# The rotary attention of a two-layer graph kernel, with a new order of work on every engine

### Which function is being tuned?

```python
h = _rmsnorm(x, ln1_w)
q = (h @ wq.T).reshape(Bx, Tx, NH, HD).transpose(0, 2, 1, 3)     # NH = 4, HD = 32
k = (h @ wk.T).reshape(Bx, Tx, NKV, HD).transpose(0, 2, 1, 3)    # NKV = 2
v = (h @ wv.T).reshape(Bx, Tx, NKV, HD).transpose(0, 2, 1, 3)
q = q * cos + _rotate_half(q) * sin
k = k * cos + _rotate_half(k) * sin
scores = jnp.einsum('bhtd,bhsd->bhts', q, k) / jnp.sqrt(jnp.float32(HD))
# causal mask, softmax, product with v, product with wo, added to x
# then: rmsnorm (ln2_w), router logits, the two best of 8 experts, and the experts
```

### What was edited?

The shared function becomes two. `edge_attention` is the old function with `rope` taken as false, written out. `rope_attention` is the rotary form with a new order:

- The input of group g+2 is turned right behind the last score of step g, and evacuated and split in step g, one step ahead of its projection.
- On VectorE the sums under the roots of both norms are finished (`front_stats`, `row_stats`); GpSimd only takes the power. Before, GpSimd ran four operations for each.
- The eight sends of a group are spread between GpSimd's other work (1, 1, 2, 2 and 2, the last two in the next step), where they were 3, 3 and 2 at the end of the units. They lag one more step.
- Routing moves a step later: positions and places of group g-3 instead of g-2. The pipeline drains in three more calls of the step, with what is out of range left out, where it was a straight list.

```diff
 # VectorE
+            def front_stats(g):
+                layer_norm_stats(v, sg, x_sb, g, stats, mv)
+                if has(g - 1):
+                    v.wait_ge(sg["base"], g)
+                v.wait_ge(sg["mean_var"], g + 1)
+                v.tensor_scalar(rstd[:, 0, :], mv[:, 1, :], LN_EPS, None, ALU.add).then_inc(sg["spread"], 1)
+                v.wait_ge(sg["spread"], rise(g, 0, 2))
+                v.scalar_tensor_tensor(rstd[:, 1, :], rstd[:, 0, :], RMS_EPS, mv[:, 1, :], ALU.mult, ALU.add).then_inc(sg["spread"], 1)
...
             def step(g, par):
-                for u in range(U):
-                    unit(g, par, u)
-                    if has(g + 1):
-                        if u == DVE_Q:
-                            front_q(g + 1, 1 - par)
-                        if u == DVE_K:
-                            front_k(g + 1)
...
+                if has(g - 2):
+                    add_back(g - 2)
+                    v.wait_ge(sg["added"], g - 1)
+                if has(g):
+                    greatest(g, 0)
+                if has(g + 2):
+                    front_stats(g + 2)
+                if has(g - 2):
+                    row_stats(g - 2)
+                if has(g + 1):
+                    rotate(g + 1, 0)
+
+                if has(g):
+                    greatest(g, 1)
+                if has(g - 3):
+                    place(g - 3, 1 - par)
+                if has(g + 1):
+                    rotate(g + 1, 1)
...
 # TensorE
+                    if has(g):
+                        score(g, par, u)
+                    if u == 0 and has(g - 3):
+                        positions(g - 3, 1 - par)
+                    if u == 3 and has(g + 2):
+                        transpose_in(g + 2)
+                    if u >= 1 and has(g):
+                        turn(g, u - 1)
...
+                    if u < 2 and has(g + 1):
+                        project(g + 1, 1 - par, 2 * u)
+                        project(g + 1, 1 - par, 2 * u + 1)
...
 # ScalarE, from the third unit on
+                if has(g):
+                    evacuate_turned(g, 1)
+                    exponent(g, 2)
+                if has(g + 2):
+                    norm(g + 2)
+                if has(g + 1):
+                    values(g + 1, 1 - par)
+                    q_head(g + 1, 1 - par)
+
+                if has(g - 1):
+                    y_in(g - 1)
+                if has(g + 2):
+                    evacuate_in(g + 2, par)
...
 # GpSimd
-            def scales(g):
-                if rope and has(g - 1):
-                    p.wait_ge(sg["base"], g)
-                if rope:
-                    double_norm_scale(p, sg, g, mv, rstd, c, c["rms_eps"])
...
+            def scale(g):
+                p.wait_ge(sg["spread"], rise(g, 1, 2))
+                p.tensor_tensor(rstd[:, :, :], rstd[:, :, :], c["minus_half"][:, 0:2 * GB].rearrange("p (n b) -> p n b", n=2),
+                                ALU.pow).then_inc(sg["rstd"], 1)
...
             def step(g, par):
+                if has(g - 4):
+                    send(g - 4, 6, 8)
+                if has(g + 2):
+                    scale(g + 2)
+                if has(g - 2):
+                    row_scale(g - 2)
+
+                if has(g + 1):
+                    rotated(g + 1, 0)
+                    rest(g + 1, 1 - par, 0)
+                if has(g - 3):
+                    send(g - 3, 0, 1)
+
+                if has(g + 1):
+                    rotated(g + 1, 1)
+                if has(g - 3):
+                    send(g - 3, 1, 2)
+                if has(g + 1):
+                    rest(g + 1, 1 - par, 1)
+                if has(g - 3):
+                    send(g - 3, 2, 4)
+
+                if has(g + 2):
+                    split_in(g + 2, par)
+                if has(g - 3):
+                    send(g - 3, 4, 6)
```

More of the change, by code:

```diff
@@ new lines, in edge_attention, with parity @@
+        ctx.push(clear_behind(nc, sg))
+        block = ctx.enter_context(nc.Block())
+        sent = [io['soft']['f1_sent0'], io['soft']['f1_sent1']]
+        fronts = {n: sg['r_' + n] for n in ('stats', 'pairs', 'squared', 'mean_var')}
+        RANK = 4
+        def parity(r, par, per):
+            return r * (per // 2) + (0 if par == 0 else -(per // 2))
+        first, both = ([io['soft'][f'a0_{n}{par}'] for par in range(2)] for n in ('first', 'both'))
+        loads = [(proj_raw, io['proj0']), (w_v, io['w_v0']), (w_o, io['w_o0'])]
@@ new lines, in edge_attention, with turned @@
+        loads += [(w_edge, io['w_edge'])]
+        RSTD = 2
+        SCALE = float(np.float32(1.0 / np.sqrt(np.float32(HD))))
+        PE_PLAN = [[('front', 0)], [], [('front', 1)], [], [('front', 2), ('back', 0)], [], [('in', 0), ('back', 1)], []]
+        ACT_Q, ACT_K, ACT_V, ACT_Y, ACT_IN = (1, 3, 5, 5, 7)
+        DVE_Q, DVE_K, DVE_MASK, DVE_NORM, DVE_ADD, DVE_HALF = (1, 3, 6, 5, 7, 7)
+        def turned(eng, g, u):
+            if reached(g, u, U):
+                eng.wait_ge(sg['pT_a'], rise(g, u, U))
@@ new lines, in edge_attention, with _, load, blocks @@
+        KB = 16 * H
+        @block.sync
+        def _(s):
+            for dst, src in loads:
+                s.dma_start(dst[:, :], src).then_inc(sg['weights'], 16)
+            def load(g, par):
+                if has(g - 2):
+                    s.wait_ge(sg['masked'], g - 1)
+                if reached(g, -U - 1, U):
+                    s.wait_ge(sg['scores'], rise(g, -U - 1, U))
+                s.dma_start(adj[:, par, :, :], io['adj'][bass.ds(GB * g, GB), :, :].rearrange('b n m -> n b m')).then_inc(sg['input'], 16)
+            def blocks(g, par):
+                s.wait_ge(sg['k_hi'], g + 1)
+                s.wait_ge(sg['k_lo'], g + 1)
+                if reached(g, -U - 1, U):
+                    s.wait_ge(sg['s_out'], rise(g, -U - 1, U))
+                if not has(g - 2):
+                    s.wait_ge(sg['zeroed_v'], 1)
+                    s.wait_ge(sg['zeroed_p'], g + 1)
+                if has(g - 1):
+                    s.wait_ge(sg['kb'], rise(g - 1, KB - 1, KB))
+                for h in range(H):
+                    rows = slice(HD * h, HD * h + HD)
+                    s.dma_start(f(k_blocks[rows, par, :, h, :, :]), f(k_split[rows, :, :]).rearrange('p s (b n) -> p s b n', b=GB)).then_inc(sg['kb'], 16)
+            def step(g, par):
+                if has(g + 1):
+                    s.wait_ge(sg['input'], rise(g, 15, 16))
+                    load(g + 1, 1 - par)
+                    blocks(g + 1, 1 - par)
+            load(0, 0)
+            blocks(0, 0)
+            over_groups(s, step)
@@ new lines, in _, with scales, split_in, gain @@
+        @block.gpsimd
+        def _(p):
+            def scales(g):
+                p.wait_ge(sg['mean_var'], g + 1)
+                p.tensor_tensor(rstd[:, 0, :], mv[:, 1, :], c['ln_eps'][:, 0:GB], ALU.add).then_inc(sg['rstd_step'], 1)
+                p.wait_ge(sg['rstd_step'], rise(g, 0, RSTD))
+                p.tensor_tensor(rstd[:, 0, :], rstd[:, 0, :], c['minus_half'][:, 0:GB], ALU.pow).then_inc(sg['rstd_step'], 1)
+            def split_in(g, par):
+                p.wait_ge(sg['xc'], g + 1)
+                p.wait_ge(sg['xc_hi'], g + 1)
+                p.tensor_tensor(xc_lo[:, par, :], xc[:, par, :], f(xc_hi[:, par, :]), ALU.subtract).then_inc(sg['xc_lo'], 1)
+            def gain(g, k):
+                par = g % 2
+                if k == 1:
+                    p.wait_ge(first[par], 16 * GB * (g // 2 + 1))
+                for b in range(GB):
+                    at = (GB * g + b) * 2 + k
+                    p.indirect_dma_start(x_sb[:, GB * g + b, :], None, io['results0'], bass.IndirectOffsetOnAxis(ap=c['slot_at'][:, at:at + 1], axis=0), compute_op=ALU.add).then_inc((first, both)[k][par], 16)
+            def step(g, par):
+                for u in range(U):
+                    if g + 3 < NG and u == 2:
+                        gain(g + 3, 0)
+                    if g + 3 < NG and u == 5:
+                        gain(g + 3, 1)
+                    if has(g + 1) and u == 0:
+                        split_in(g + 1, 1 - par)
+                    if has(g + 2) and u == 3:
+                        scales(g + 2)
+            for g in range(2):
+                gain(g, 0)
+            for g in range(2):
+                gain(g, 1)
+            scales(0)
+            split_in(0, 0)
+            p.memset(f(k_blocks[:, 0, 1, :, :, :]), 0.0).then_inc(sg['zeroed_p'], 1)
+            p.memset(f(k_blocks[:, 1, :, :, :, :]), 0.0).then_inc(sg['zeroed_p'], 1)
+            scales(1)
+            gain(2, 0)
+            gain(2, 1)
+            for g in range(NG):
+                step(g, g % 2)
@@ new lines, in rope_attention, with sb @@
+def rope_attention(nc, io, x_sb, x2_sb, c):
+    H = 4
+    HD = D // H
+    U = GB
+    NPROJ, VH = 4, 2
+    KB = 16 * H
+    RANK = 4
+    SCALE = float(np.float32(1.0 / np.sqrt(np.float32(HD))))
+    with ExitStack() as ctx:
```

(123 more changed lines are left out.)

800 lines of the change are left out of this document (445 added, 355 removed).

### What does the profiler show before the change?

One profiled execution on the slowest core, in us unless ns is written; L12 is line 12 of the kernel. 1 busy time (PEld: TensorE's weight loads), 2 busy tenths in 40 slices (PEclk: granted clock), 3 DMA queues, 4 the chain that ended last, 5 costly groups with the idle time before them and its releaser, 6 DMA issues. The chain is left out here.

```text
span 2135.4 us, 31233 instructions
## 1 busy us (share of the span) xinstructions
PE 1633.8 (77%) x9011; PEld 1343.8 (63%) x9011; DVE 1305.0 (61%) x3549; ACT 984.1 (46%) x2200; POOL 1103.8 (52%) x1095
## 2 busy tenths in 40 slices
PE   4999999996188833999999667676767638888880
PEld 3777777775166622888888556565666526676760
DVE  3666666666266634898898545554554437665664
ACT  2333233322066622777777455454545325555550
POOL 1154445444444448666661145656655546776761
PEclk9999999998599975999999778877787759999995
DMA  7865456540166622433332011111110135333337
GB/s 203 242 150 130 114 142 152 129 115 30 61 201 203 203 59 36 66 58 58 63 54 45 16 27 31 35 30 36 40 33 26 42 129 179 124 99 125 123 105 237
DMA packets 140750, 210.83 MB, mean 99 GB/s; under 512 B 24342, under 2 KB 83482, under 8 KB 137574
## 3 DMA queue, kind: packets, MB, share of 16 engines
q1 hardware_dynamic: 91414, 110.92, 20.1%
q0 software_dynamic: 49088, 97.56, 16.4%
q10 hardware_dynamic: 144, 1.11, 0.2%
HBM read 126.62 MB, written 91.53 MB: 102 GB/s over the span
## 5 line engine op out<-in xcount | busy, mean ns | idle before, releaser
L1895 POOL DMA_INDIRECT x_sb<-results,slot_at x128 | 198.7, 1552 | 63.8 <-issue 31.1
L787 POOL DMA_INDIRECT rows<-g_row,g_slot_i x128 | 128.6, 1005 | 182.4 <-DVE g_slot_i L660 146.4
L1523 ACT ACTIVATE a_probs<-a_scores,a_top 128x128 f32<-128x128 f32 x512 | 163.7, 392 | 90.1 <-DVE a_top L1738 88.4
L2227 POOL DMA_INDIRECT halves<-f_yr,f_xr x156 | 162.7, 1043 | 80.7 <-issue 42.2
L1328 PEld LDWEIGHTS a_bank<-a_v_ones,a_probsT 128*128 128x128 f32 x1536 | 190.7, 195 | 0.1
L1328 PE MATMUL a_bank<-a_v_ones,a_probsT 128*128 128x17 f32 (+1 forms) x1536 | 188.9, 260 | 0.0
L1531 ACT ACTIVATE a_probsT<-a_bank 128x512 f32<-128x512 f32 x192 | 112.4, 586 | 153.3 <-PE a_bank L1314 152.7
L1733 DVE SCALAR_TENSOR_TENSOR a_scores<-a_adj,a_w_edge,a_bank 128x128 f32<-128x128 f32 x512 | 143.0, 341 | 50.3 <-PE a_bank L118 31.9
L116 PE MATMUL f_bank<-f_xt_hi,f_wt 128*128 128x512 f32 x312 | 135.4, 434 | 46.0 <-DMA f_wt<-w_dram,f_w_at 45.6
L1857 POOL DMA_INDIRECT rows<-a_row,a_slot_i x128 | 124.6, 973 | 38.2 <-issue 38.2
L2135 DVE TENSOR_TENSOR f_work<-f_work,f_bank 128x512 f32<-128x512 f32 x117 | 80.5, 688 | 97.1 <-PE f_bank L118 97.1
(11 more groups left out here) (367 smaller groups left out, 4778.2 us busy)
## 6 DMA issues: line engine op xcount, KB each, us to landing
rows<-vacant SPq DMA_DIRECT2D x128, 260.0 KB
results<-f_yr SPq DMA_DIRECT2D x39, 256.0 KB, 2.1
w_dram<-g_split SPq DMA_DIRECT2D x32, 288.0 KB, 2.5
a_k_blocks<-a_k_split SPq DMA_DIRECT2D x128, 64.0 KB
a_k_blocks<-a_k_split SPq DMA_DIRECT2D x64, 128.0 KB
f_work<-halves SPq DMA_DIRECT2D x16, 512.0 KB, 5.0
g_raw<-in_w SPq DMA_DIRECT2D x16, 288.0 KB, 3.6
w_dram<-g_split SPq DMA_DIRECT2D x8, 513.5 KB, 4.3
```

The source lines that it names most:

```text
L787: p.indirect_dma_start(rows, bass.IndirectOffsetOnAxis(ap=slot_i[:, par, k, b:b + 1], axis=0), row[:, par, b, k, :], None).then_inc(sent[p ...
L1523: i = a.activation(probs[:, u % 2, bass.ts(h, N)], src[:, bass.ts(h, N)], ACT.Exp, bias=top[:, u % 2, h:h + 1])
L1895: p.indirect_dma_start(x_sb[:, GB * g + b, :], None, io["results0"], bass.IndirectOffsetOnAxis(ap=c["slot_at"][:, at:at + 1], axis=0), com ...
L2227: p.indirect_dma_start(halves, bass.IndirectOffsetOnAxis(ap=tile_row(n, b, D + 1, D + 2).bitcast(U32), axis=0), yr[:, n % YR, b, :], None, ...
```

### How long did it take before?

| what | value |
|---|---|
| time, median of three | 2132.85 us (2132.52 to 2137.87) |
| the profiled execution's own time | 2137.23 us |
| its span | 2135.4 us |
| busy over the span: TensorE, VectorE, ScalarE, GpSimd | 77%, 61%, 46%, 52% |
| granted TensorE clock over the span | 0.868 of full speed |
| first and last indirect send of routed rows in the rotary stage | 1320.0 and 1725.7 us |

### What happened to the run time?

Change in run time: -4.6%.

The changed kernel takes 2036.33 us (median of four executions, 2034.72 to 2038.34), the kernel before 2133.57 us beside it. The ratio is 0.9541, with a 95% interval of 0.9525 to 0.9558: 97 us less.

What follows compares the result with a forecast made beforehand. The prediction took each rotary step as a chain of hand-overs, with TensorE's work the largest floor; 5 us a step over 16 steps, 80 us, off 2133 gave 2053 us, between 2010 and 2108 us.

Steps and rivals of the forecast that it cites:

- The two waits go: Rotary stage, TensorE: waits for the input's low part (44.4 us) and ScalarE's copy of the values (61.2 us) would be filled.
- 8.1 us a step: Rotary stage, TensorE: the two waits together, taken over 13 steps; not all of it was expected back.
- 10 us a step that still fits: GpSimd in the rotary stage: eight sends at 1.25 us each; GpSimd then needs about 19 us, under TensorE's floor.
- The query's copy behind the values brings new waits: ScalarE in the rotary stage: the query's high part stands behind the values, so new short waits arise; no separate size.
- VectorE's rotation behind the norm sums: VectorE's first rotation stands behind two sets of norm sums, one waiting for ScalarE's base; new short waits, no separate size.
- 5 us a step, 80 us: Rotary stage: the gain taken from the 8.1 us of waits, 5 us in each of 16 steps, 80 us.
- a floor of 21.9 us: Rotary stage: TensorE's work in a step of 30.8 us, the largest floor of any engine, about 21.9 us.
- The drain counts as nothing: End of the rotary stage: three more steps, still bounded by the last groups' sends, counted as nothing.
- The way to the other side: Rotation behind sums delays the next first score, step 31.5 us; routing lag adds 8 us at drain: 2152 us; slower 0.08.

### Why was the prediction right, and where its reasons were not?

**The main cause.** Before, TensorE stood still twice a step behind GpSimd's line. GpSimd's four norm operations and three sends stood ahead of the query's rotation sum; ScalarE waited for that sum to copy the query's high part, with the next input's norm and the values' copy behind in its own line, and so TensorE stood idle for 5.6 us ahead of the input's turn in one step of the trace. Taking the sends out of that place, with nothing else changed, gave 66 of the 97 us (2067.3 us). The change's gain has two parts: over 15 of the stage's steps TensorE's idle time fell by 60.2 us (130.4 to 70.2) and its busy time by 31.9 (305.2 to 273.3), with the granted clock up from 0.78 to 0.86. The change has a second remedy, the query's copy behind the values: in the changed kernel, lumping the sends again cost 3 us, putting the copy ahead of the norm again gained 4.5 us, and both together cost 39 us. The rest, some 31 us, is in part argued: it comes from the hand-overs that show once the first is gone. The split a step ahead, added to the sends' move, only passed TensorE's wait on to the routing's row norm (2074.1 us); turning the routed rows later as well, as the change does in its own way, brought 2051.8 us. Putting the norm sums back in the changed kernel cost 18.5 us, which is near the 15.5 us that then still lack to 2036.3. The later routing and the earlier place of the input's turn were not tried by themselves, so what each of them gives is not shown.

**The two waits go: right.** The prediction took TensorE's waits for the input's low part and for the values' copy as what the change attacks. It had them at 8.1 us a step, the sum over 13 steps; by the matmuls that waited, four to a step, it is 3.7 and 5.3, so 9.0. After the change neither is seen, and TensorE's idle time over 15 steps fell by 60.2 us, 4.0 a step.

**Why they go: wrong for the larger one.** The prediction gave both to the input's turn a step ahead and counted the eight sends only as GpSimd's load, 10 us a step that still fits. Their place was what mattered, not their sum. With evacuation and split moved a step ahead alone the kernel took 2102.5 us; with the sends moved alone 2067.3.

**The query's copy behind the values brings new waits: half right.** The prediction counted this order on ScalarE against the gain. With the sends spread, as the change has them, it does cost 4.5 us. What the prediction missed is that the order is also one of the two remedies: with the sends in lumps it saves 36 us (2075.5 to 2039.7), and on the kernel before, alone, 27.

**VectorE's rotation behind the norm sums: right.** It stands as TensorE's largest remaining wait, 30.9 us over 44 matmuls, four to a step: 2.8 us a step. With the norm sums back on GpSimd it is 4.2 us in all. But the sums' move as a whole pays: GpSimd's row norm comes earlier, and without it TensorE waited 30.7 us in 280 us for that.

**5 us a step, 80 us: the mis-sized term.** The 15 steps fell by 6.1 us each on average; the first four gave 10.9 us together, the later ones 5.8 to 7.4 each and the last 10.0. The prediction held TensorE's own work fixed, a floor of 21.9 us at the clock that the rows of before showed. That work fell from 305.2 to 273.3 us over 15 steps, 2.1 us a step, with the granted clock up from 0.78 to 0.86. Idle time alone would have given 60 us, less than the 80 forecast. So the time lies well inside the range partly by luck: the waits gave back less than the prediction took, and the shorter work, which it put at nothing, gave more.

**The drain counts as nothing: right.** It took 73.8 us before and 72.1 after. Of a group's eight sends only the last two lag a step more than before (six still go three steps behind their group), so the lag of the sends had little to cost. The way to the other side, a longer first wait and a longer drain, is seen in no row.

What stays open: why moving the split as well as the sends was 7 us slower than the sends alone. Over the 15 steps it lost 2.6 us: idle time was 9.2 us less and busy time 11.8 more, at a clock of 0.82 against 0.84, and the rows don't say why that pattern of gaps got less of it. Another 3.9 us lie between the last rotation sum and the last send (72.2 us against 68.3), and no run shows their cause.

### What carries over to other kernels?

Where the profile names a copy on one engine as the releaser, follow what that copy itself waited for, and what stood in line behind it: here a batch of sends on GpSimd held TensorE through ScalarE. When several engines run fixed orders, removing one hand-over shows the next, so price a change by what waits next, not by the sum of the waits it attacks. Look at TensorE's busy time as well as its idle time: one long gap in place of two, with no less idle time, made the same work 32.5 us shorter here.

### What did the runs show of the hardware?

**A third of the gain is TensorE's own work at a higher granted clock.** In the kernel before there were two gaps a step, of 3.6 and 5.6 us in the step looked at. Behind the 3.6 us gap a projection's matmuls start 0.43 us apart; later in the step the same matmuls start 0.23 us apart. Its timeline, the second and third matmul of a projection behind the gap and of one later:

```profile
1460.45 0.63 PE L117 MATMUL a_bank<-a_xc_lo,a_proj_hi 128*128 128x512 f32 x1
1460.88 0.63 PE L118 MATMUL a_bank<-a_xc_hi,a_proj_lo 128*128 128x512 f32 x1
...
1467.01 0.39 PE L117 MATMUL a_bank<-a_xc_lo,a_proj_hi 128*128 128x512 f32 x1
1467.24 0.40 PE L118 MATMUL a_bank<-a_xc_hi,a_proj_lo 128*128 128x512 f32 x1
```

The granted clock by the profile was 0.50 in the first of these places (1459.9 to 1462.5 us) and 1.00 in the second (1466.7 to 1468.1): the levels of 1.2 and 2.4 GHz. The Trainium skill, "TensorE: Matmul & The Clock Gate" (What's actually happening), says that the clock has a half and a full rate, set by how busy TensorE has been; the two distances agree with it.

In this step the clock fell to 0.50 twice, in the 3.6 us gap and again in the 5.6 us gap, and rose while TensorE worked behind each (at 0.50 from 1459.0 to 1465.5 and from 1479.5 to 1486.0 us, at 1.00 between). With the query's copy moved alone on the kernel before, it fell once a step. There, gaps of 1.0 and 2.1 us passed at 1.00 (1463 to 1470 us); in the gap of 6.8 us it fell, and it was at 0.50 from 1473 to 1479 us and at 1.00 again from 1480. With no less idle time in all, that kernel's mean granted clock was 0.85 instead of 0.78, and the busy time of its 15 steps 272.7 us instead of 305.2. Idle time alone does not rank the clock either: with the norm sums back in the changed kernel idle time was 63.2 us against 70.2, and the clock 0.81 against 0.86.

**Lines are kept strictly.** In the kernel before, TensorE had ended the values' product at 1472.2 us, and ScalarE copied it at 1480.2, behind an instruction that waited. The Trainium skill, "TensorE: Matmul & The Clock Gate" (Architectural detail), calls ScalarE's and VectorE's queues strict first in, first out; the trace agrees for ScalarE.

**Small VectorE operations lengthen beside GpSimd's.** The norm's shift, 128x8, took 0.17 us before (median) and 1.07 after; the choice of experts, 128x32, 0.18 and 1.27. In one step after the change the shift ran from 1444.73 to 1445.91 and GpSimd's sum from 1444.61 to 1445.89: it ends when that does. By the means of the two (1.12 and 1.10 us against 0.17 and 0.18) some 1.9 us of VectorE's step go there after the change, and TensorE's new wait of 17.3 us hangs on the choice. The changed kernel with the sends in lumps bears this out for the choice. There the split on GpSimd no longer falls on the choice, no sum or split runs beside it, and it takes 0.17 us again; TensorE's wait for it is 0.1 us. First the changed kernel, one step and the group, then with the lumps:

```profile
1452.64 1.27 POOL L2124 TENSOR_TENSOR a_xc_lo<-a_xc,a_xc_hi 128x512 fp32r<-128x512 f32 x1
1452.69 1.27 DVE L1978 TENSOR_SCALAR a_chosen<-a_rank 128x32 bf16<-128x32 f32 x1
...
L1978 DVE TENSOR_SCALAR a_chosen<-a_rank 128x32 bf16<-128x32 f32 x11 | 14.0, 1272 | 0.0
```

```profile
L1978 DVE TENSOR_SCALAR a_chosen<-a_rank 128x32 bf16<-128x32 f32 x10 | 1.7, 171 | 0.0
...
L1751 PE MATMUL a_bank<-a_chosen,before 128*128 128x32 bf16 x12 | 2.8, 235 | 0.1
```

The Trainium skill, "Advanced Engine Details and Errata" (VectorE Performance Modes), says that the second port of VectorE to the local memory is shared with GpSimd, and that GpSimd's instructions and those of VectorE that use both ports block each other. The lengths agree; that these two operations use both ports is seen in no row.
